# A four-layer network on eight cores: rows of expert weights fetched by DMA, interleaved heads, and a third attention with keys on the partitions

## The edit

Three things. (1) In all feed-forward layers the token weights go from SBUF to DRAM in one DMA and come back by DMA as rows on all 128 partitions; the spreading matmuls, ScalarE's copies and some keep-clock matmuls go. The gated layers get a third pair of PSUM banks for hidden activations, a longer lag between hidden and output (f1 4 to 6, f2 8 to 11), and another order of ScalarE's and VectorE's work. In f0 and f3 VectorE does the last addition. (2) In a1 the score and mask matmuls of the two heads alternate, and the mask matmul takes 64 rows of a product of two tables. (3) a2 computes scores with queries on the partitions only for their maximum, moves the negated maximum into a spare row (16 of 32) of the queries, whose counterpart in the keys is one, and computes the scores again with keys on the partitions; the exponentials go straight to the product with values, which carries a column of ones, and the division comes after it.

```diff
-A2_W = 3 * C * P
+A2_W = QUADS * 2 * C * P
-... Ffn("f1", 16, 2, True, 16, 16, 4, T, 3, 4, 2, 4), Ffn("f2", 32, 1, True, 40, 33, 6, T, 5, 8, 4, 8)
+... Ffn("f1", 16, 2, True, 16, 16, 4, T, 3, 6, 2, 4), Ffn("f2", 32, 1, True, 40, 33, 6, T, 5, 11, 4, 8)
...
-            def spread_out(self, pe, u, bank):
-                pick = identr[:, u:u + 1].broadcast_to([P, P])
-                for i in range(self.f.halves):
-                    pe.matmul(out, pick, cwt_hi[...], start=True, stop=False)
-                    mm = pe.matmul(out, pick, cwt_lo[...], start=False, stop=True)
+            def rows_out(self, act):
+                self.wait(act, "cwt", 1)
+                act.dma_start(self.cw_dram, self.cwt).then_inc(self.sem("rows_out"), 16)
+            def rows_in(self, act):
+                self.wait(act, "rows_out", 16)
+                for i, (a, b, tile) in enumerate(self.chunks):
+                    act.dma_start(tile, self.cw_dram[a:b, :].unsqueeze(0).broadcast_to([P, b - a, self.f.width])).then_inc(self.sem(f"rows{i}"), 16)
...
             def bank(self, G, i):
-                return ps[:, 2 * (G % 2) + i, 0:self.f.width]
+                return ps[:, (0, 2, 6)[G % 3] + i, 0:self.f.width]
+            turn_at  {"f1": (4, 0), "f2": (6, 0)};  out_at {"f1": (4, 1), "f2": (6, 0)};  in_at {"f1": (6, 1), "f2": (9, 0)}
...
-                        if g == 0 and 0 <= v < f.rows:
-                            if v == 0:
-                                keep_clock(pe, 6)
-                            self.spread_out(pe, v, 6 + v % 2).then_inc(self.sem("spread"), 1)
-                            act.copy(self.cwb[v % 2], ps[:, 6 + v % 2, 0:w])
...
 (a1)
-                for h in range(2):
-                    for c, key in ((0, 0), (T, P)):
-                        pe.matmul(ps[:, 4 + h, c:c + N - key], k[:, key:key + P], q[:, key:N], start=True, stop=False)
-                        mm = pe.matmul(ps[:, 4 + h, c:c + P], identr[:, :], hider[:, :], start=False, stop=True)
+                for c, key in ((0, 0), (T, P)):
+                    for h, rows in heads:
+                        pe.matmul(ps[:, 4 + h, c:c + N - key], k1[n % 2][rows, key:key + P], q1[n % 2][rows, key:N], start=True, stop=False)
+                    for x in range(2):
+                        for h, rows in heads:
+                            mm = pe.matmul(ps[:, 4 + h, c:c + P], hide_key[rows, cols], hide_query[rows, cols], start=False, stop=(x == 1))
...
 (a2, new)
+            def score(n):
+                pe.wait_ge(sem("a2_m"), n)
+                for h in range(H4):
+                    mm = pe.matmul(ps[:, h, 0:N], q2[j][r, i * P:(i + 1) * P], k2[j][r, :], start=True, stop=True)
+            def maxima(n):
+                dve.wait_ge(sem("a2_s"), n + 1)
+                dve.tensor_reduce(nmx2[:, n // 2, n % 2, :, ONE], ps[:, 0:H4, 0:N], AX.X, ALU.max, negate=True)
+            def place(j):
+                for i in range(2):
+                    mm = pe.transpose(ps[:, 4 + j, i * P:(i + 1) * P], nmx2[:, j, i].rearrange("p h x -> p (h x)"), ident)
+            def lowered(j):
+                dve.tensor_tensor(q2[j][:, 0:N - 1], q2[j][:, 0:N - 1], ps[:, 4 + j, 0:N - 1], ALU.add)
+            def unit(u):
+                pe.wait_ge(sem("a2_e"), u - 2)
+                for i in range(2):
+                    mm = pe.matmul(ps[:, unit_bank(u) + i, 0:N], k2[j][r, t * P:(t + 1) * P], q2[j][r, :], start=True, stop=True)
+            def exps(u):
+                act.activation(pt2[j % 2][:, t, 2 * p:2 * p + 2, :], ps[:, b:b + 2, 0:N], ACT.Exp)
+            def mix(j):
+                for t in range(2):
+                    for h in range(H4):
+                        pe.matmul(ps[32 * h:32 * h + 32, b, 0:N], vt2[:, t, H4 * j + h, :], pt2[j % 2][:, t, h, :], ...)
+            def add(c):
+                dve.reciprocal(rc2, ps[:, 7, 0:N])
+                dve.tensor_tensor(zo2, ps[:, 6, 0:N], rc2, ALU.mult)
+                dve.tensor_tensor(HT[:, c, 0:N], HT[:, c, 0:N], zo2, ALU.add)
+ order on PE: values, project(0), project(1), score(0), project(2), score(1), project(3), score(2), last_queries,
+              score(3) to score(7) with place(n - 4), unit(0) to unit(3), last_keys, then units with mix and final
```

More of the change, by code:

```diff
@@ L87 @@
 LOADS += [("a1", n, A1_W) for n in range(HP)] + FFNS[1].loads()
-LOADS += [("a2", n, A2_W) for n in range(QUADS)] + FFNS[2].loads()
+LOADS += [("a2v", 0, C * D), ("a2", 0, A2_W)] + FFNS[2].loads()
 LOADS += [("a3_in", 0, 2048), ("a3_delta", 0, 2048), ("a3_bcout", 0, 128 + 1024)] + FFNS[3].loads()
@@ L135, in build @@
         route_grp, route_grpr = (sb(f"route_{x}", [P, TILES, 10]) for x in ("grp", "grpr"))
-        cwt_hi, cwt_lo = (sb(f"cwt_{x}", [P, 2 * OWN], fr) for x in ("hi", "lo"))
+        cwt = sb("cwt", [P, T])
         ring = sb("ring", [P, RING, RING_W])
@@ L660, in __init__ @@
                 self.red, self.grp, self.grpr = route_red[:, :, 0:nt], route_grp[:, 0:nt, :], route_grpr[:, 0:nt, :]
-                self.cwth, self.cwtl = (x[0:f.rows, 0:f.halves * f.piece].rearrange("p (i t) -> p i t", i=f.halves) for x in (cwt_hi, cwt_lo))
+                self.cwt = cwt[0:f.rows, 0:w]
+                self.cw_dram = nc.dram_tensor(f"{self.p}_rows", (f.rows, w), f32, kind="Internal").ap()
                 self.slots = f.ahead + 1
@@ L712, in turn, with weight_row @@
                 mm.then_inc(self.sem("cwps"), 1)
-            def spread_out(self, pe, u, bank):
-                pick = identr[:, u:u + 1].broadcast_to([P, P])
-                piece = self.f.piece
-                for i in range(self.f.halves):
[L719 to L726, removed]
+            def rows_out(self, act):
[5 more added lines that the diff above has]
+                    act.dma_start(tile, self.cw_dram[a:b, :].unsqueeze(0).broadcast_to([P, b - a, self.f.width])).then_inc(self.sem(f"rows{i}"), 16)
+            def weight_row(self, eng, u):
+                for i, (a, b, tile) in enumerate(self.chunks):
+                    if a <= u < b:
+                        self.wait(eng, f"rows{i}", 16)
+                        return tile[:, u - a, :]
             def hidden(self, pe, u, g):
@@ L915, in turned @@
             def turned(self, dve):
-                f, half = self.f, self.f.width // self.f.halves
+                f = self.f
                 self.wait(dve, "cwps", 1)
[L919 to L926, removed]
+                dve.tensor_copy(self.cwt, ps[0:f.rows, f.route_bank + 1, 0:f.width]).then_inc(self.sem("cwt"), 1)
         class Gated(Layer):
@@ L936, in place @@
                 self.wd = [[al.take(f"{p}wd{s}{x}", f.dn_w, dtype=fr) for x in ("hi", "lo")] for s in range(4)]
+                cut = f.rows // 2
+                early = al.take(f"{p}rowsa", cut, w)
                 assert al.at <= floor
@@ L940, in place, with turn_at, out_at, in_at @@
                 self.sig = [ar.take(f"{p}sig{s}", w) for s in range(2)]
-                self.cwb = [ar.take(f"{p}cwb{s}", w) for s in range(2)]
-                if p == "f1":
-                    self.cwt = ar.take(f"{p}cwt", w, rows=f.rows)
+                late = ar.take(f"{p}rowsb", f.rows - cut, w)
+                first = 2
+                self.chunks = [(0, first, early[:, 0:first, :]), (first, cut, early[:, first:cut, :]), (cut, f.rows, late)]
             def bank(self, G, i):
-                return ps[:, 2 * (G % 2) + i, 0:self.f.width]
+                return ps[:, (0, 2, 6)[G % 3] + i, 0:self.f.width]
             def steps_range(self):
                 return range(self.f.units + self.f.lag + 3)
+            @property
+            def turn_at(self):
+                return {"f1": (4, 0), "f2": (6, 0)}[self.p]
+            @property
+            def out_at(self):
+                return {"f1": (4, 1), "f2": (6, 0)}[self.p]
+            @property
+            def in_at(self):
+                return {"f1": (6, 1), "f2": (9, 0)}[self.p]
             def pe(self, pe):
@@ L1028, in dve @@
                     v, l = s - f.lag, s - f.lag - 2
[L1029 to L1032, removed]
                     for g in range(f.groups):
+                        if (s, g) == self.turn_at:
+                            for _ in route:
+                                pass
+                        if g == 0 and 0 <= l < f.units:
+                            self.wait(dve, "hi", l + 1)
+                            hi, lo = self.hid[l % 3]
+                            dve.tensor_tensor(lo, self.prod[l % len(self.prod)], hi.bitcast(f32), ALU.subtract).then_inc(self.sem("hid"), 1)
                         if s < f.units:
@@ L1064, in pool @@
                 f = self.f
[L1065 to L1072, removed]
+                for v in range(f.units):
+                    cwb = self.weight_row(pool, v)
+                    self.wait(pool, "raw", f.groups * (v + 1))
+                    q = self.prod[v % len(self.prod)]
```

(182 more changed lines are left out.)

364 lines of the change are left out of this document (103 added, 261 removed).

## What the kernel has to compute

```python
# layer 1 attention: causal, softmax over the QUERIES (axis -2), 16 heads of 64
scores = where(causal_mask, -inf, einsum('bqhd,bkhd->bhqk', q, k))
z = einsum('bhqk,bkhd->bqhd', softmax(scores, axis=-2), v)
# layer 2 attention: no mask, softmax over keys, 16 heads of 16, 257 tokens
energy = einsum('bqhd,bkhd->bhqk', q, k)
attn = softmax(energy / sqrt(256.), axis=-1)
out = einsum('bhqk,bkhd->bqhd', attn, v)
# feed-forward layers: every expert on every token, times that token's weight
out = out + we[:, None] * (silu(x @ Wg) * (x @ Wu) @ Wd)     # layer 2: 32 experts, top 6
h = h + attention(layernorm(h)); h = h + ffn(layernorm(h))
```

## The kernel as it stood

| | before |
|---|---|
| time, median of 3 | 704.2 us (704.1 to 704.29) |
| profiled execution, its own time | 702.42 us |
| its span (slowest core) | 700.9 us |
| TensorE matmul busy (PE) | 654.1 us, 93% |
| VectorE (DVE) | 438.9 us, 63% |
| ScalarE (ACT) | 341.4 us, 49% |
| GpSimd (POOL) | 141.2 us, 20% |
| DMA | 78.76 MB, mean 112 GB/s |

### Profiler output for the unedited kernel

The page is one execution under the profiler, slowest core; times in us unless marked ns, Lnnn a source line. Parts: engine busy times, 40 slices in busy tenths (PEclk is TensorE's granted clock), DMA queues, the critical chain, the costliest instruction groups (busy, mean ns, idle before and its releaser), DMA issues.

```text
span 700.9 us, 16596 instructions; the slowest of 8 cores (696.7 to 700.9 us)
## 1 busy us (share of the span) xinstructions
PE 654.1 (93%) x5493; PEld 596.0 (85%) x5493; DVE 438.9 (63%) x1029; ACT 341.4 (49%) x872; POOL 141.2 (20%) x168
## 2 busy tenths in 40 slices
PE   8799988999999999888998999989998899989997
PEld 6799888989998877688997866788998788879997
DVE  1677658888684555568988267568887547971001
ACT  2723228355462434356665256456766457633331
POOL 0113100014431000002224000003333336650111
PEclk9999999999999999999999999999999989999999
DMA  8614352743321133353241450113443110105720
GB/s 244 201 62 166 119 201 89 221 151 119 136 70 35 40 141 122 125 176 121 69 144 61 139 162 2 61 61 121 155 129 115 62 60 1 62 1 182 269 93 9
DMA packets 12738, 78.76 MB, mean 112 GB/s; under 512 B 1392, under 2 KB 1776, under 8 KB 4976
## 3 DMA queue, kind: packets, MB, share of 16 engines
q1 hardware_dynamic: 12656, 77.70, 33.0%
HBM read 77.56 MB, written 0.13 MB: 111 GB/s over the span
## 4 chain that ended last, share of the span: by engine, by line
PE 76%; DVE 8%; issue 7%; ACT 6%; POOL 1%; DMA 1%; ACTq 0%; DVEq 0%; POOLq 0%; SPq 0%
PE ps L270 31%; PE ps L1145 4%; PE ps L742 4%; PE ps L189 4%; PE ps L403 2%; PE ps L1856 2%; PE ps L1305 2%; PE ps L442 1%; PE ps L1512 1%; PE ps L1306 1%; PE ps L1490 1%; PE ps L1325 1%; DVE hb L2003 1%; PE ps L1294 1%; PE ps L277 1%
## 5 line engine op out<-in xcount | busy, mean ns | idle before, releaser
L189 PE MATMUL ps<-consts 128*128 128x128 f32 x424 | 59.6, 281 | 1.2 <-DVE HT L1426 1.2
L189 PEld LDWEIGHTS ps<-consts 128*128 128x128 f32 x424 | 52.7, 193 | 8.6 <-issue 8.3
L1070 POOL TENSOR_TENSOR f2prod<-f2prod,f2cwb 128x258 f32<-128x258 f32 x32 | 27.5, 858 | 136.0 <-ACT f2cwb L1012 135.1
L1258 POOL TENSOR_TENSOR HT<-HT,f0scaled 128x516 f32<-128x516 f32 x9 | 28.8, 3201 | 105.2 <-DVE f0scaled L1216 105.0
L1070 POOL TENSOR_TENSOR f1prod<-f1prod,f1cwb 128x516 f32<-128x516 f32 x16 | 21.6, 1355 | 139.2 <-ACT f1cwb L1012 139.1
L2003 DVE TENSOR_TENSOR_SCAN hb<-dA,h,ps 128x256 f32<-128x256 f32 x64 | 42.5, 723 | 8.6 <-PE ps L1866 5.0
L1180 ACT ACTIVATE f0raw<-ps 128x516 f32<-128x516 f32 x36 | 22.1, 613 | 44.2 <-PE ps L270 42.2
L1185 ACT ACTIVATE f3hid<-ps,vecs 128x130 f32<-128x130 f32 x64 | 20.2, 366 | 34.0 <-PE ps L742 33.5
L1856 PE MATMUL ps<-dg,dt 128*128 128x256 f32 x128 | 35.0, 398 | 0.9 <-DVE hb L2003 0.9
L1214 DVE SCALAR_TENSOR_TENSOR f3scaled<-ps,vecs,f3cwb 128x130 f32<-128x130 f32 x16 | 4.8, 348 | 44.6 <-ACT f3cwb L1168 44.6
L1936 ACT ACTIVATE dA<-d,a3c 128x256 f32<-128x256 f32 x64 | 28.3, 500 | 8.1 <-DVE hb L2003 7.5
(11 more groups left out here) (606 smaller groups left out, 2305.6 us busy)
## 6 DMA issues: line engine op xcount, KB each, us to landing
ring<-in_w_f_up SPq DMA_DIRECT2D x33, 1024.0 KB, 4.8
ring<-in_w_f_dn SPq DMA_DIRECT2D x25, 1024.0 KB, 4.8
ring<-in_w_a SPq DMA_DIRECT2D x8, 706.0 KB, 17.2
ring<-in_w_a SPq DMA_DIRECT2D x8, 577.5 KB, 4.4
ring<-in_w_a SPq DMA_DIRECT2D x4, 384.0 KB, 3.3
ring<-in_w_a_in SPq DMA_DIRECT2D x1, 1024.0 KB, 6.0
ring<-in_w_a_delta SPq DMA_DIRECT2D x1, 1024.0 KB, 8.0
consts<-in_consts SPq DMA_DIRECT2D x1, 813.0 KB, 8.4
```

What stands on the lines that cost most here:

```text
L189: pe.matmul(ps[:, bank, 0:P], x, x, start=True, stop=True)
L1070: pool.tensor_tensor(q, q, over(self.cwb[v % 2], f.groups), ALU.mult).then_inc(self.sem("raws"), 1)
L1258: pool.tensor_tensor(self.h[:, :, 0:w], self.h[:, :, 0:w], self.scaled[u % 2], ALU.add).then_inc(self.sem("added"), 1)
```

## A guess before measuring

TensorE was taken to bound the kernel wherever the change acts. From 704.2 us, 11 (third attention), 15.5 (weight rows) and 3 (second attention) came off, giving 675; small waits made it 677 us, between 664 and 690.

## On the chip

Run time went down by 2.5%.

| | before | after |
|---|---|---|
| time, median | 704.15 us (701.99 to 704.29, 4 runs) | 686.12 us (685.86 to 686.32, 4 runs) |
| ratio | | 0.9746, 95% interval 0.973 to 0.9763 |
| profiled span, slowest core | 700.9 us | 684.1 us |
| spans of the 8 cores | 696.7 to 700.9 us | 669.9 to 684.1 us |
| granted TensorE clock, mean of each core | 0.977 to 0.992 | 0.943 to 0.961 |

The kernel became 18.0 us faster, 2.5%. The page of the changed kernel: engine times, the granted clock in fortieths of the span, and the chain that ended last by engine.

The account below looks back on a forecast made before the run.

Parts of the forecast that it names:

- Second attention: heads on separate row halves may overlap, about 0.4 us a pair, 3 us.: Second attention: score matmuls of two heads on separate row halves may overlap, about 0.4 us for each of 8 pairs, 3 us.
- four heads in 0.72 us: Third attention before the change: four heads' scores take 0.72 us, cited as a sign that heads on separate row halves overlap.
- Third attention 11 us less: Third attention: about 59 us falls to some 48 us with transposes, division and copies gone and scores computed twice, 11 less.
- The round of scores and maximum: Third attention: a round of four heads costs 0.72 + about 1.3 + 0.2 us, and eight rounds cost 18 us.
- way to slower: Half clock in third attention's maximum chain and second scores, broadcast rows delaying weight loads: some 35 us more, 710 us; slower 0.04.
- 6 + 18 us: Third attention, first part: projections ahead cost about 6 us and eight rounds of scores and maximum 18 us.
- 18 + 5 us: Third attention, second part: second scores with last keys and mixes cost about 18 us, the tail about 5.
- Weight rows 15.5 us: All four feed-forward layers: spreading matmuls (about 12 and 3 us) and keep-clocks (3 us) go; 15.5 us taken as the gain.
- VectorE may keep a quarter of the gain in f2: Third feed-forward layer: VectorE is busy 25.67 of 30 us, so a quarter of the weight-row gain there may stay behind.

## Afterwards

### Why the time fell into the forecast's range, but not where forecast

The main cause of the 18.0 us is the second attention, the causal one whose score and mask matmuls were rearranged. With its scores put back whole the kernel took 705.1 us, against 704.15 before and 686.12 with the change. The other two parts together brought nearly nothing: on the mean of the cores the third attention became 2.6 us longer and the feed-forward layers 5.3 us shorter.

The forecast was 677 us, between 664 and 690, and faster. Range and direction held, with two thirds of the 27 us forecast. That the sum came so near is luck: the second attention gave 13 us more than its term, the third attention 14 us less and the weight rows 10 us less.

- **"Second attention: heads on separate row halves may overlap, about 0.4 us a pair, 3 us."** The mechanism was right, the size five times too small: the stage went from 74.5 to 58.6 us, and the block of a pair of heads from 3.02 to 1.26 us, eight times 1.76 or 14 us. With the heads alternated but the masks still on 128 rows the block took 1.70 us (kernel 690.07 us): this overlap alone is 1.32 us a pair, above all because a 257-column score with a 128-row mask behind it holds TensorE for 0.62 us and two heads' scores share that time (0.63 us). The part that the forecast left out is the masks. On 64 rows they too run beside those of the other head, and TensorE does not change between matmuls on 64 and on 128 rows: the same score holds it for 0.35 us when a 64-row matmul follows. With 64-row masks but the heads in order the block took 1.96 us (kernel 691.79 us), and even there the trace shows the second head's score beside the first head's masks. One head alone needs 1.25 us in that run, so of the 1.76 us about 0.5 is the 64-row masks as such and about 1.2 the overlap (an estimate from these rows). The Trainium skill, TensorEngine Tiling (Array Packing), Key Properties, states that changing the tiling mode, not just the tile, drains the engine, and that different tiles work in parallel. The trace agrees with both: 0.62 against 0.35 us, and two heads' scores in the 0.63 us of one. The forecast read "four heads in 0.72 us" as the price of overlap alone and never asked what stands between two score matmuls; that is the step that failed.

- **"Third attention 11 us less."** The step that failed is the clock: the sum took the full one throughout. The stage became 2.6 us longer, 66.3 us for 63.7. The round of scores and maximum was sized right at full clock: 2.2 us forecast, 2.21 us measured with matmuls put into its waits. In the changed kernel it took 2.74 us. TensorE was idle for about 6 of 17 us there and its granted clock averaged 0.56 (one stretch at 1.2 GHz, 17.1 us in seven cores and 13.7 in the eighth), so that the scores of four heads took 1.27 us instead of 0.72. Four matmuls in each of the five waits gave 680.12 us, 6.0 us less. The forecast had this as its way to slower, and priced it at 35 us together with a delay of weight loads. The fall of the clock came true and cost 6 us; a wait for weights does not show in the slowest core's feed-forward layers. Projections and rounds, forecast as 6 + 18 us, took about 27 at full clock. The other miss is the second half, the second scores, mixes and tail, forecast as 18 + 5 us: with the chain's clock restored it still took about 30 us, from the first second score at 402.9 to the next norm at 433.5. The division after the product is a 1.78 us reciprocal and two 0.44 us passes, twice; TensorE idles 2.44 us behind the first, and a stretch at half clock follows.

- **"Weight rows 15.5 us."** Measured 5.3 over the four feed-forward layers. What was taken out of them was worth more than its term: with the trip of the rows through DRAM left out too, the four layers take 357.2 us, 28.5 less than before, though that also holds the third pair of banks and the new order of work, which were not parted from it. The step that failed is that the trip had no term: it costs 23 us (380.4 against 357.2). The forecast put it only among the ways to slower, as a delay of weight loads. What shows is waiting for the rows: the 33 KB write of f2 released its reader after 7.25 us, the 14 rows after it arrived 12.70 us later, and f0's write kept ScalarE for 4.99 us. When GpSimd issued the reads, f0 lost 7.4 us, f1 1.5 and f2 nothing: in f0 the queue's owner stood still, in f2 the rows were late. How much of their lateness is traffic is open: the core's DMA engines were busy for all of 8 us while f2's rows came (366 GB/s), and no run parted the waits from the traffic. The Trainium skill, DMA: Bandwidth & Descriptors, Anatomy of one DMA — SWDGE (gpsimd) path, puts the fixed cost of a DMA issued by GpSimd at about 2.0 us. The small writes, issued by ScalarE, took 5.6 us (f0) and 7.3 us (f2) until the reader could start, the latter in a stretch where the core's DMA moved 178 GB/s. The measurement decides.

- **"VectorE may keep a quarter of the gain in f2 (the third feed-forward layer)."** It is busy all of a 10 us stretch in f2's middle in the changed kernel. What this bound is worth was not tried.

The 2.5 us gained ahead of f0, where the change only takes out VectorE's copies that filled the old tables, stay unexplained.

### What to carry to other kernels

Before sizing a change of matmul order, list the row count of every matmul in the order they are issued. A 128-row matmul between two heads' 64-row ones ended their overlap here, and the change from 64 to 128 rows cost about 0.27 us behind a 257-column score. Price a trip through DRAM by its release and its arrival, 5.6 to 7.3 us and 6 to 13 us here, place the first use behind both, and let a queue issue the dependent read whose engine has nothing else to do. Price a serial chain between TensorE and another engine at both clocks: here it ran at 1.2 GHz until its waits were filled.

### What the runs showed of the hardware

- Two heads' 64-row matmuls on different halves of the rows take no longer than one head's: 0.63 us for both, 0.62 us for one, 257 columns in float32 with a 128-row matmul behind; 0.35 us in either case with a 64-row matmul behind.
- Matmuls on different halves of the rows need not start in the order of the program: with 64-row masks and one head after the other in the program, the second head's first score started at 247.68 us, ahead of two of the first head's masks (247.87 and 248.01).
- A reciprocal of 128 x 257 elements read from PSUM took 1.78 us on VectorE, where a product or a sum of that size took 0.44 us.
- Twenty matmuls whose result nobody reads, in five groups of about 1.1 us in waits of the third attention, took 6.0 us off the kernel; the granted clock there was 1.00 (2.4 GHz) with them and 0.56 without.
